# Attention in blocks of a long and a short query tile of one head, in place of blocks of one tile of both heads

### What does this kernel compute?

```python
def attn(x, Wq, Wkv, Wo, bo):            # on layernorm(x)
    q = heads_of(x @ Wq)                  # (4, 16, 1024, 64)
    k, v = heads_of(x @ Wkv)
    s = einsum('bhid,bhjd->bhij', q * 64 ** -0.5, k)
    gm = max(s, axis=-1)                  # over the whole row, later keys too
    p = where(causal_mask, 0.0, exp(s - gm))
    out = einsum('bhij,bhjd->bhid', p, v) / (sum(p, axis=-1) + 1e-8)
    return merge(out) @ Wo + bo
x = x + attn(layernorm(x))
x = x + ffn(layernorm(x))                 # 8 experts, routed, and a shared one; the change leaves it alone
```

### What was edited?

A pair still has eight blocks, but a block now takes two tiles of one head: block pairs (0,1), (2,3), (4,5), (6,7) take tiles (7, 0), (4, 3), (6, 1) and (5, 2), the first of the two blocks for one head and the second for the other. So each block has nine key tiles of exponentials, scaling and transposes, and each block carries half of the products with the values of a group. On TensorE the transposes of the long tile of two blocks before stand between the two steps' scores, and those of the short tile at the end of the block; the unit stands in front of the products with the values, as before. The low parts of q and k move from VectorE to GpSimd, which makes both parts from an fp32 copy that ScalarE takes out of the bank; the copies of the finished heads move from VectorE to ScalarE. There are six buffers of probabilities instead of eight, three of their transposes, and fewer of the products with the values cover two tiles in one instruction.

```diff
-P_SLOTS = 8
-LAG_T = 4
+P_SLOTS = 6
...
+GROUPS = ((0, 7), (3, 4), (1, 6), (2, 5))
+PLACES = ((0, 3), (1, 2), (0, 3), (1, 2))
+UNITS = (("q", 0), ("q", 1), ("project", 0), ("k", 0), ("k", 1), ("v", 0), ("v", 1), ("project", 1))
...
+        def tile_of(block, k):
+            return GROUPS[block // 2 % 4][1 - k]
...
+        def products(g):
+            short, long = GROUPS[g]
+            rest = [(j, 1, False, False) for j in range(short + 1, long + 1)]
+            if short == 0:
+                return [(0, 0, True, True), (0, 1, True, False)] + rest[:-1] + [(long, 1, False, True)]
+            return [(0, None, True, False)] + rest + [(j, None, False, j == short) for j in range(1, short + 1)]
...
+            def split(m, what, c):                      # GpSimd
+                i = PARTS.index((what, c))
+                high, rest = (q_high, q_low) if what == "q" else (k_high, k_low)
+                pool.wait_ge(wide_ready, (m - 1) * 4 + i + 1)
+                nc.gpsimd.tensor_scalar(high[m % 2][:, half(c)], wide[i % 2][:], 1.0, 1.0,
+                                        ALU.mult, ALU.mult).then_inc(high_ready, 1)
+                pool.wait_ge(high_ready, m * 4 + i + 1)
+                nc.gpsimd.tensor_tensor(rest[m % 2][:, half(c)], wide[i % 2][:],
+                                        high[m % 2][:, half(c)].bitcast(F32), ALU.subtract).then_inc(low_ready, 1)
...
             for n in range(PAIRS):                      # ScalarE
                 for e in range(BLOCKS):
-                    if n * BLOCKS + e > 0:
-                        exps(*divmod(n * STEPS + 2 * e - 1, STEPS))
-                    for u in late_steps(n, e):
-                        take_T(u)
-                    exps(n, 2 * e)
-                    take_unit(n, e)
+                    block = n * BLOCKS + e
+                    if block > 0:
+                        exps(block - 1, 1)
+                        take_unit(*divmod(block - 1, BLOCKS))
+                    if n > 0 and e % 4 == 0:
+                        take_heads(n - 1, e // 4)
+                    if block >= 2:
+                        take_T(block - 2, 0)
+                    exps(block, 0)
+                    if block >= 2:
+                        take_T(block - 2, 1)
...
             for n in range(PAIRS):                      # VectorE
                 for e in range(BLOCKS):
-                    if e == 4 and n > 0:
-                        take_heads(n - 1, 1)
-                    if e == 7:
-                        take_heads(n, 0)
...
-                    finish_unit(n, e)
+                    if UNITS[e][0] == "project" and n > 0:
+                        add(n - 1, UNITS[e][1])
...
             for n in range(PAIRS):                      # TensorE
                 for e in range(BLOCKS):
-                    late = late_steps(n, e)
-                    for u in late[:1]:
-                        transposes(u)
-                    scores_of(n, 2 * e)
-                    scores_of(n, 2 * e + 1)
-                    for u in late[1:]:
-                        transposes(u)
+                    block = n * BLOCKS + e
+                    scores_of(block, 0)
+                    if block >= 2:
+                        transposes(block - 2, 0)
+                    scores_of(block, 1)
                     unit(n, e)
-                    for back, two, first, end in (VALUES if n else VALUES_FIRST)[e]:
-                        if n >= back:
-                            values(n - back, two, first, end)
+                    if block >= 4:
+                        values((block - 4) // 2, block % 2 == 1)
+                    if block >= 2:
+                        transposes(block - 2, 1)
```

More of the change, by code:

```diff
@@ L130, in build @@
         rden = sb("rden", [P, STEPS])
-        flat = [[b[:].rearrange("p j q -> p (j q)")[:, 0:GT * P] for b in two] for two in probsT]
-        ffn_in = [flat[0][i].rearrange("p (t d) -> p t d", d=D) for i in range(2)]
-        ffn_T = flat[1]
+        ffn_in = [xT[:, (6 + i) * HALF:(7 + i) * HALF].rearrange("p (t d) -> p t d", d=D) for i in range(2)]
+        ffn_T = [b[:].rearrange("p j h q -> p (j h q)")[:, 0:GT * P] for b in probsT[0:2]]
         w_high, w_low = q_high[0], q_low[0]
@@ L196, in build @@
         low_ready = sem("low_ready")
+        wide_ready = sem("wide_ready")
         swapped = sem("swapped")
@@ L269, in before, with middle @@
             return (g - 1, j - LAG_DOWN + GT) if prev else None
-        def late_steps(n, e):
-            first = n * STEPS + 2 * e - LAG_T
-            return [u for u in (first, first + 1) if 0 <= u < PAIRS * STEPS]
+        def tile_of(block, k):
+            return GROUPS[block // 2 % 4][1 - k]
         def new_batch(n):
             return (n + 2) // HP if n % HP == HP - 2 and n + 2 < PAIRS else None
[L281 to L290, removed]
+        def products(g):
[4 more added lines that the diff above has]
+            return [(0, None, True, False)] + rest + [(j, None, False, j == short) for j in range(1, short + 1)]
+        def middle(g):
+            columns = [2 if tile is None else 1 for _, tile, _, _ in products(g)]
+            return min(k for k in range(len(columns)) if 2 * sum(columns[:k]) >= sum(columns))
         @block.sync
@@ L472, in take_T, with take_wide, take_heads @@
                     turned[:, :, 0:(t + 1) * DH].rearrange("p r (j q) -> p r j q", q=DH)).then_inc(t_taken, 1)
+            def take_wide(m, what, c):
+                i = PARTS.index((what, c))
+                sc.wait_ge(filled, m * 4 + i + 1)
+                at_least(sc, low_ready, m * 4 + i - 1)
+                nc.scalar.activation(wide[i % 2][:], m_ps[:], ACT.Copy,
+                                     scale=QSCALE if what == "q" else 1.0).then_inc(wide_ready, 1)
+            def take_heads(n, c):
+                sc.wait_ge(pv_done, n * 4 + 2 * (c + 1))
+                at_least(sc, projected, (n - 1) * 2 + c + 1)
+                nc.scalar.copy(heads[:, half(c)], o_ps[:]).then_inc(o_taken, 1)
@@ L498, in _ @@
                         nc.scalar.copy(w_high[:], w_wide).then_inc(w_high_ready, 1)
-            exps(PAIRS - 1, STEPS - 1)
-            for u in (*late_steps(PAIRS, 0), *late_steps(PAIRS, 1)):
-                take_T(u)
+            end = PAIRS * BLOCKS
+            exps(end - 1, 1)
+            take_heads(PAIRS - 1, 0)
+            for block in (end - 2, end - 1):
+                for k in range(2):
+                    take_T(block, k)
+            take_heads(PAIRS - 1, 1)
             sc.wait_ge(var_ready, 3)
@@ L685, in norm_group @@
                 last.then_inc(f_normed, 1)
[L687 to L694, removed]
             for n in range(PAIRS):
                 for e in range(BLOCKS):
-                    if e == 4 and n > 0:
-                        take_heads(n - 1, 1)
-                    if e == 7:
-                        take_heads(n, 0)
[L702 to L705, removed]
+                    block = n * BLOCKS + e
+                    if n == 0:
+                        for b, c, _ in LATER_X.get(e, ()):
+                            normalise(b, c)
                     if n == PAIRS - 1 and e < 6:
                         statistics(range(4 * e, 4 * e + 4))
[L708 to L716, removed]
-                    finish_unit(n, e)
+                    row_max(block, 0)
+                    if block > 0:
+                        denominators(block - 1)
+                    mask(block, 0)
+                    if block > 0:
+                        invert(block - 1)
+                    row_max(block, 1)
+                    mask(block, 1)
+                    if UNITS[e][0] == "project" and n > 0:
+                        add(n - 1, UNITS[e][1])
                     if n == PAIRS - 1 and e == 6:
@@ L729, in _ @@
             norm_group(1, 1)
+            add(PAIRS - 1, 0)
             add(PAIRS - 1, 1)
@@ L885, in project, with scores_of, transposes @@
                 last.then_inc(projected, 1)
[L887 to L889 removed]
+            def scores_of(block, slot):
+                n, s, t, h = block // BLOCKS, 2 * block + slot, tile_of(block, slot), block % 2
+                i = n % 2
+                if block % BLOCKS == 0 and slot == 0:
                     pe.wait_ge(swapped, (n + 1) * SWAP_DMAS * 16)
[L891 to L895 removed]
+                at_least(pe, exp_done, s - 1)
+                three = ((q_high, q_high_swap, k_high, k_high_swap), (q_low, q_low_swap, k_high, k_high_swap),
+                         (q_high, q_high_swap, k_low, k_low_swap))
+                for k, (queries, q_swap, keys, k_swap) in enumerate(three):
                     for c in range(2):
                         rows = slice(c * DH, (c + 1) * DH)
[L899 removed]
+                        qs = (queries if c == h else q_swap)[i][rows, tile_cols(t)]
                         ks = keys[i][rows, half(c)] if c == h else k_swap[i][rows, :]
[L901 removed]
```

(76 more changed lines are left out.)

181 lines of the change are left out of this document (80 added, 101 removed).

### Where does the old version spend its time?

One profiled execution on the slowest core, in us unless ns is written; L12 is line 12 of the kernel. 1 busy time (PEld: TensorE's weight loads), 2 busy tenths in 40 slices (PEclk: granted clock), 3 DMA queues, 4 the chain that ended last, 5 costly groups with the idle time before them and its releaser, 6 DMA issues.

```text
span 1354.9 us, 32723 instructions
## 1 busy us (share of the span) xinstructions
PE 1282.8 (95%) x12636; PEld 912.2 (67%) x12636; DVE 1100.6 (81%) x2265; ACT 867.2 (64%) x1907; POOL 443.5 (33%) x576
## 2 busy tenths in 40 slices
PE   4899999999999999999999999999999999969898
PEld 2566666666666666666666666666666666648787
DVE  5888888878888888888888888788888888968886
ACT  3666666776676767766666666767676676634443
POOL 3423232333333333333333333333333332322322
PEclk8999999999999999999999999999999999989999
DMA  6122222212111122222222222121112222000000
GB/s 183 48 48 48 48 48 48 48 40 48 40 33 34 46 48 48 48 48 48 49 48 48 48 48 48 40 48 36 32 38 48 48 48 64 2 1 8 17 15 24
DMA packets 34325, 59.65 MB, mean 44 GB/s; under 512 B 7104, under 2 KB 17408, under 8 KB 34176
## 3 DMA queue, kind: packets, MB, share of 16 engines
q1 hardware_dynamic: 29952, 55.50, 17.1%
q10 hardware_dynamic: 4224, 2.10, 0.5%
HBM read 5.15 MB, written 2.10 MB: 5 GB/s over the span
## 4 chain that ended last, share of the span: by engine, by line
PE 64%; DVE 23%; ACT 6%; issue 5%; POOL 1%; DMA 1%; SPq 0%; ACTq 0%; DVEq 0%; POOLq 0%
PE s_ps L901 22%; PE o_ps L927 15%; DVE neg_max L643 12%; PE turned L912 10%; PE m_ps L876 5%; ACT probs L460 4%; PE m_ps L868 3%; DVE s_ps L649 3%; PE m_ps L870 2%; PE m_ps L869 2%; PE turned L1067 2%; DVE k_low L618 1%; DVE heads L662 1%; ACT probsT L470 1%; PE turned L1057 1%
## 5 line engine op out<-in xcount | busy, mean ns | idle before, releaser
L643 DVE TENSOR_REDUCE neg_max<-s_ps 128x1 f32<-128x1024 f32 x512 | 623.9, 1219 | 74.0 <-PE s_ps L901 73.9
L380 POOL TENSOR_SCALAR probs<-probs,rden 128x640 f32<-128x640 f32 (+7 forms) x512 | 375.2, 745 | 766.6 <-DVE rden L658 766.6
L470 ACT COPY probsT<-turned 128x640 f32<-128x640 f32 (+7 forms) x512 | 327.1, 639 | 285.7 <-PE turned L912 281.8
L460 ACT ACTIVATE probs<-s_ps,neg_max 128x640 f32<-128x640 f32 (+7 forms) x512 | 381.3, 746 | 83.0 <-DVE s_ps L649 82.2
L927 PE MATMUL o_ps<-probsT,v 128*64 128x256 f32 (+1 forms) x2688 | 299.8, 359 | 2.0 <-ACT probsT L470 1.9
L912 PEld LDWEIGHTS turned<-ident,probs 64*128 64x128 f32 x4608 | 196.5, 138 | 129.7 <-issue 72.8
L901 PE MATMUL s_ps<-k_high,q_high 64*128 64x512 f32 x512 | 236.9, 463 | 16.9 <-ACT probs L460 9.8
L912 PE MATMUL turned<-ident,probs 64*128 64x64 f32 x4608 | 242.2, 228 | 9.1 <-POOL probs L380 3.5
L901 PE MATMUL s_ps<-k_high_swap,q_high_swap 64*128 64x512 f32 x512 | 237.7, 464 | 10.9 <-ACT probs L460 9.3
L927 PEld LDWEIGHTS o_ps<-probsT,v 128*64 128x64 f32 x2688 | 165.3, 137 | 105.4 <-issue 45.3
L901 PE MATMUL s_ps<-k_low,q_high 64*128 64x512 f32 x512 | 201.6, 394 | 0.0
(11 more groups left out here) (135 smaller groups left out, 1577.5 us busy)
## 6 DMA issues: line engine op xcount, KB each, us to landing
q_high_swap<-q_high SPq DMA_DIRECT2D x64, 256.0 KB, 3.5
q_low_swap<-q_low SPq DMA_DIRECT2D x64, 256.0 KB, 4.7
k_high_swap<-k_high SPq DMA_DIRECT2D x64, 128.0 KB, 2.9
k_low_swap<-k_low SPq DMA_DIRECT2D x64, 128.0 KB, 3.0
stream<-in_L_attn_x SPq DMA_DIRECT2D x4, 512.0 KB, 5.9
out<-wqk ACTq DMA_DIRECT2D x8, 256.0 KB, 2.3
wo<-in_L_attn_Wo SPq DMA_DIRECT2D x1, 512.0 KB, 6.8
wqk<-in_L_attn_Wq SPq DMA_DIRECT2D x1, 448.0 KB, 6.5
```

The lines of the kernel that those rows point to most:

```text
L380: nc.gpsimd.tensor_scalar(pr[:, 0:(t + 1) * P], pr[:, 0:(t + 1) * P], rden[:, s:s + 1], 1.0, ALU.mult, ALU.mult).then_inc(scaled, 1)
L460: nc.scalar.activation(probs[s % P_SLOTS][:, 0:(t + 1) * P], s_ps[s % 2][:, 0:(t + 1) * P], ACT.Exp, bias=neg_max[:, s:s + 1], accum_out=e ...
L470: nc.scalar.copy(buf[:, 0:t + 1, tile_cols(t % 2)].rearrange("p j (r q) -> p r j q", r=2), turned[:, :, 0:(t + 1) * DH].rearrange("p r (j ...
L643: nc.vector.tensor_reduce(neg_max[:, s:s + 1], s_ps[s % 2][:], AX.X, ALU.max, negate=True)\
```

### How long did it take before?

| | before |
|---|---|
| median of 3 runs | 1360.63 us (1358.23 to 1360.72) |
| profiled execution, its time | 1356.77 us |
| span of its profile | 1354.9 us, mean granted TensorE clock 0.988 |
| PE busy | 1282.8 us (95%) |
| DVE busy | 1100.6 us (81%) |
| ACT busy | 867.2 us (64%) |
| POOL busy | 443.5 us (33%) |
| chain that ended last, by engine | PE 64%, DVE 23%, ACT 6%, issue 5% |

### What happened to the run time?

Run time went up by 0.57%.

| | before | after |
|---|---|---|
| median | 1360.68 us (1358.23 to 1361.2, 4 runs) | 1368.18 us (1366.67 to 1368.6, 4 runs) |
| ratio to before | | 1.0057, 95% interval 1.0039 to 1.0074 |
| span of the profiled execution | 1354.9 us | 1366.0 us |
| DVE busy | 1100.6 us (81%) | 975.4 us (71%) |
| chain, by engine | PE 64%, DVE 23%, ACT 6% | PE 88%, DVE 7%, ACT 2% |

A forecast was written before the change was run, and what follows sets the result against it. TensorE, 95% busy, was taken to bound the attention loop: 1360.6 - 34 (stalls removed) - 8 (waiting hidden by modelled ends) + 20 (second scores behind transposes) = about 1339 us, range 1314 to 1372 us.

The forecast's parts named there:

- the new order would take stalls away and add none: Attention loop on TensorE: stalls shrink by 34 us, waiting hidden by modelled ends by 8 us; no new waits in the sum.
- The way to the other side that the prediction named: ScalarE's short exponentials behind the copy of short transposes delay the next block's second scores: 0.25 us a block, 64 us, 1403 us.
- stalls of the old order would go: TensorE's waits before scores and transposes: most of 36.9 us goes, taken as 34 us, plus 8 us hidden by modelled ends.
- The rows of idle time that carried the estimate: Profile rows of TensorE's idle time before scores and transposes: 16.9 + 10.9 + 9.1 = 36.9 us, over half behind exponentials.
- second scores behind transposes would cost 20 us: On TensorE, scores following a transpose take 0.79 us against 0.71 us behind scores: 0.08 us more, 20 us at 256 blocks.
- narrower products cost nothing: TensorE's products with the values, fewer of them covering two tiles in one instruction: no loss expected.
- VectorE's relief would help: Ridding VectorE of low parts and head copies, with equal blocks and a transpose between scores, removes most stalls, 34 us together.

### Why was the prediction wrong?

The prediction was 1339 us and faster with a chance of 0.70; the kernel came out at 1368.2 us, 1.0057 times the time before (1.0039 to 1.0074). That the time lies inside the stated range of 1314 to 1372 us, near its end, is luck: the sum missed waits of about 50 us, which a larger gain and cheaper switches than forecast made up for in part.

**The step that failed: that the new order would take stalls away and add none.** The prediction counted the transposes between the two scores of a block, and the moves between engines, among the things that end stalls, worth 34 us and 8 us more, and put waits inside the new order at nothing in its sum. The main cause of the loss is two such waits for ScalarE, each in TensorE's path:

- The long tile's transposes write the same PSUM tile as the short tile's at the end of the block before. ScalarE must copy those out in between, and only 0.78 us of first scores separate the two. Behind a short tile of four key tiles, whose copy takes 0.59 us, the long transposes started 1.02 us after the first scores instead of 0.78 us, 0.14 us behind the end of the copy.
- The second scores need the buffer that the exponentials of the previous block's short tile read, and ScalarE took that same copy before these exponentials. In five of the eight blocks of a pair the second scores started 0.14 us behind their end.

Two edits show it. With the short transposes moved in front of the products with the values, and nothing else changed, neither wait is left: from the start of a block's first scores to the start of its unit (the q, k, v or projection work that each block carries) TensorE took 2.04 us instead of 2.25 us, 53 us over 256 blocks. That kernel took 1346.6 us, 22 us less than the changed kernel, since the rest of a block took 0.12 us longer in that order, 31 us in all. With only the copy of the short transposes cut to one key tile (in 29 of 32 pairs, leaving out the rest of the short tile's transposed probabilities) the kernel took 1335.1 us, 33 us less than the changed kernel; by the distances between starts some 21 us of that came from the first wait and some 8 us from the second.

**The way to the other side that the prediction named** was the second of these waits: short exponentials behind the copy, and second scores behind those. It priced it at 0.25 us in every block, 64 us in all, and left it out of its forecast, since TensorE seemed to have enough to do meanwhile. It was open in the changed kernel, together with the wait for the copy that the prediction didn't name. With the exponentials put in front of the copy, and nothing else changed, the kernel took 1365.0 us, only 3 us less, because the copy then came later and its own wait grew. With the two scores put next to each other and nothing else changed, it took 1454.5 us: there nothing covers the exponentials.

**That stalls of the old order would go: right, and undersized.** The prediction took 42 us. With the new blocks, the two steps' scores next to each other as in the kernel before, and the short exponentials in front of the copy, the kernel took 1310.5 us, 50 us less than before; with the end of the attention reordered too, 1304.3 us. The rows of idle time that carried the estimate were no measure of it: they held 6.8 us of a wait at the first scores for the first keys to land, which stayed in the changed kernel (8.0 us), and they missed what modelled ends hide.

**That second scores behind transposes would cost 20 us: right in kind, and somewhat smaller.** Twelve score matmuls take 1.44 to 1.46 us side by side and 2 x 0.75 us when parted, which is 10 to 15 us over 256 blocks. The kernel without waits but with parted scores took 2.04 us from a block's first scores to its unit, the one with the scores together 2.00 us, which gives 10 us, and 17 us if a stall that the latter keeps in one block of a pair (0.24 us) is left out. No run changes this alone.

**That narrower products cost nothing: right.** With six more products per head and pair split in two the kernel took 1368.2 us, the time of the changed kernel.

**That VectorE's relief would help: not borne out.** The move of the low parts and the head copies alone, on the old blocks, took 1395.9 us, 35 to 37 us more than before. On the fastest kernel, both put back on VectorE cost 3 us (1307.4 against 1304.3 us). What is then left of the change is the blocks of a long and a short tile, GpSimd's high parts, and ScalarE's fp32 copy, which empties the bank of q and k without VectorE. The gain belongs to these with the two orders; the blocks are the likely part, but no run has them without the fp32 copy. That VectorE held 23% of the chain before was no measure of what its work cost.

**A smaller miss: the end.** The last projection waited for an add that stood behind 11.62 us of waiting for square roots and 2.14 us of normalising; with these reordered the changed kernel took 1361.7 us, 6.4 us less, a part of which may be the higher granted clock there. The prediction looked at the loop alone.

The account in round numbers: 50 us won in the loop, about 53 lost to the two waits and about 10 to the parted scores, as estimated from the distances between starts. That would leave 13 us lost, where 7.5 were measured; the difference is not accounted for.

### What carries over to other kernels?

Where a new order places two users of one single buffer close together, write down how long the copy between them takes and what work separates them, and what else the copying engine does behind that copy: here 0.59 us of copy and its handover did not fit behind 0.78 us of scores, the exponentials behind the copy held the next scores, and about as much as the new blocks had won was lost to the two. When an engine is busy for 95% of the span with modelled ends, compare the distances between starts of its instructions, since the idle columns stay empty. And try edits of order on two engines together: putting the two scores next to each other on TensorE cost 86 us by itself, taking the short exponentials before the copy on ScalarE gave 3 us by itself, and both gave 58 us.

### What did the runs show of the hardware that was not expected?

In the kernel before with only the work moved off VectorE, a VectorE sum over 128x2 elements took 0.71 us when it was issued during GpSimd's subtraction, and ended within 0.03 us of it; over that whole kernel its mean was 346 ns against 168 ns before the move, and without that sum it took 18.6 us less. The reciprocal of the same size never took more than 166 ns there, but it never ran beside a GpSimd instruction, so this says nothing about whether it would wait. VectorE's row maximum, which did run beside the same subtractions, kept its 1.21 us. The Trainium skill, "SBUF — State Buffer", section "Who interferes with whom", states that VectorE's `tensor_scalar` can, in modes that use two ports, take a port pair that it shares with GpSimd, and that whichever of the two issues first has the pair for its whole instruction while the other is blocked; the trace agrees for this sum.

In the chains, whose ends are modelled, six score matmuls cost 0.72 us behind other scores (half of 1.44 us), 0.75 us between transposes, and 0.89 us behind the products with the values. By the starts a block took 0.12 us longer from its unit to the next first scores when the short transposes stood in front of the products instead of behind them (2.42 against 2.30 us). So the order of the kinds of product on TensorE moved about 0.12 us a block with no change in the work.
